# Last expert stage of a two-layer language-model tower: row transposes, a group's residual add and two stores moved to other places in the order

### Which function is being tuned?

```python
def _L1_ffn_ref(x, Wg, bg, W1, b1, W2, b2):
    gate_scores = jnp.einsum('bsd,ed->bse', x, Wg) + bg
    topk_scores, topk_idx = jax.lax.top_k(gate_scores, K)          # K = 2 of E = 8
    topk_probs = jax.nn.softmax(topk_scores, axis=-1)
    combine = jnp.sum(topk_probs[..., None] * jax.nn.one_hot(topk_idx, E, dtype=x.dtype), axis=-2)
    out = jnp.zeros_like(x)
    for e in range(E):
        h = jax.nn.relu(jnp.einsum('bsd,hd->bsh', x, W1[e]) + b1[e])
        y = jnp.einsum('bsh,dh->bsd', h, W2[e]) + b2[e]
        out = out + combine[..., e:e + 1] * y
    return out
...
h = h + _L1_ffn_ref(_layernorm(h, axis=-1), ...)
```

### What does the change do?

On TensorE the transposes of groups 2 and 3 move from behind the down products of steps 6 and 7 to behind the up products of steps 10 and 11, which stand ahead of the down products of steps 8 and 9; ScalarE copies them out after step 11, where it did so after step 9. The transpose back of group 0 now stands ahead of the second half's gate, and VectorE adds group 0 to the residual ahead of the routing, where it did so behind it. The plan of PSUM banks follows, and the transpose back and the gate share one pair, where each took a pair of its own. Of the last group's four stores two are issued by ScalarE, where all were issued by SyncE.

```diff
@@ plan_psum
-        if batch[-1] == 7:
+        if batch[-1] == 9:
             beside(("xm", 1, 2), ("xm", 1, 3))
-        if batch[-1] == 9:
-            beside(("gate", 1, 1))
+            beside(("at", 1, 0), ("gate", 1, 1))
...
-        if batch[-1] in (9, 17, 25):
+        if batch[-1] in (17, 25):
             beside(("at", 1, (batch[-1] - 9) // E))
@@ SyncE
-            def store(g):
+            def store(g, halves=(0, 1)):
                 taken(sp, ("at", 1, g))
-                for h in range(2):
+                for h in halves:
...
-            store(3)
+            store(3, (0,))
@@ ScalarE
-                if n == 9:
+                if n == 11:
                     turned_out(1, 2)
                     turned_out(1, 3)
...
+            taken(act, ("at", 1, 3))
+            for jb in range(2):
+                dst = out[4 * 3 + 2 + jb].rearrange("(j p) d -> p j d", p=P)
+                src = gsl(Hs, 3).rearrange("p (b j k d) -> p b j k d", b=2, j=2, k=2)[:, jb, :, 1, :]
+                act.dma_start(dst, src).then_inc(out_done, 16)
@@ VectorE
                 if n == 9:
+                    mixed(1, 0)
                     routed(1, 1)
                 if n == 11:
                     route_weights(1, 1)
-                if n == 9:
-                    mixed(1, 0)
@@ TensorE
                 if n + 1 < STEPS:
                     up(1, BATCHES[i + 1])
+                if n == 9:
+                    turn_stream(1, 2)
+                    turn_stream(1, 3)
                 down(1, batch)
...
-                if n == 7:
-                    turn_stream(1, 2)
-                    turn_stream(1, 3)
                 if n == 9:
+                    turn_back(1, 0)
                     gate(1, 1)
-                    turn_back(1, 0)
```

### Where does the old version spend its time?

One profiled execution on the slowest core, in us unless ns is written; L12 is line 12 of the kernel. 1 busy time (PEld: TensorE's weight loads), 2 busy tenths in 40 slices (PEclk: granted clock), 3 DMA queues, 4 the chain that ended last, 5 costly groups with the idle time before them and its releaser, 6 DMA issues.

```text
span 560.0 us, 8932 instructions
## 1 busy us (share of the span) xinstructions
PE 504.8 (90%) x3126; PEld 265.8 (47%) x3126; DVE 389.4 (70%) x954; ACT 369.9 (66%) x616; POOL 63.9 (11%) x82
## 2 busy tenths in 40 slices
PE   1998989999999999658999999999879998999995
PEld 0566686445433333445656655665543434333331
DVE  5868687876635756578999999999873375433444
ACT  0366736857567663448999999899847755576651
POOL 3000000400000000011432342233110000000000
PEclk9977988999999999779999999999999999999999
DMA  6930110322112221300000000000001312223221
GB/s 198 259 52 0 36 24 0 103 53 76 62 60 74 75 77 38 113 0 2 1 2 2 2 1 1 2 1 1 2 2 32 123 37 77 57 80 86 85 76 38
DMA packets 26300, 28.14 MB, mean 50 GB/s; under 512 B 11184, under 2 KB 16848, under 8 KB 26192
## 3 DMA queue, kind: packets, MB, share of 16 engines
q1 hardware_dynamic: 23952, 26.98, 16.6%
q10 hardware_dynamic: 2304, 0.58, 0.7%
HBM read 26.24 MB, written 1.31 MB: 49 GB/s over the span
## 4 chain that ended last, share of the span: by engine, by line
PE 69%; DVE 13%; ACT 11%; issue 3%; DMA 2%; SPq 1%; DVEq 0%; ACTq 0%
PE banks L1643 19%; PE banks L1655 18%; ACT Hd L821 6%; PE banks L1757 5%; PE banks L1835 4%; PE banks L1778 3%; PE banks L1814 3%; PE banks L1826 3%; DMA Ph<-in_itok 2%; PE banks L1479 2%; PE banks L1791 2%; PE banks L1566 1%; DVE Mm L1342 1%; DVE mom L976 1%; PE banks L1802 1%
## 5 line engine op out<-in xcount | busy, mean ns | idle before, releaser
L723 ACT ACTIVATE Hd<-banks,b1all 128x512 f32<-128x512 f32 x128 | 76.3, 702 | 38.8 <-PE banks L1643 38.7
L723 ACT ACTIVATE Ph<-banks,b1all 128x512 f32<-128x512 f32 x128 | 75.7, 703 | 30.2 <-PE banks L1643 30.2
L1201 DVE SCALAR_TENSOR_TENSOR Tmp<-banks,b2col,Wb 128x512 f32<-128x512 f32 x56 | 42.0, 750 | 76.0 <-PE banks L1655 74.9
L1643 PE MATMUL banks<-XT,w1m 64*128 64x512 f32 x256 | 62.2, 620 | 2.4 <-DVE Hs L1212 2.4
L1643 PE MATMUL banks<-Ph,w1m 64*128 64x512 f32 x256 | 61.6, 619 | 0.3 <-ACT Ph L709 0.3
L1655 PE MATMUL banks<-Hd,w2m 128*64 128x512 f32 x256 | 58.9, 599 | 0.0
L1655 PE MATMUL banks<-Ph,w2m 128*64 128x512 f32 x256 | 58.4, 598 | 0.0
L593 POOL TENSOR_TENSOR l1stat<-l1stat,power 128x8 f32<-128x8 f32 x28 | 46.2, 1649 | 2.3
L1643 PEld LDWEIGHTS banks<-XT,w1m 64*128 64x128 f32 x256 | 26.2, 190 | 31.7 <-issue 24.7
L1205 DVE TENSOR_TENSOR Rest<-Rest,Tmp 128x512 f32<-128x512 f32 x56 | 38.8, 692 | 1.9
L1643 PEld LDWEIGHTS banks<-Ph,w1m 64*128 64x128 f32 x256 | 25.9, 190 | 28.1 <-issue 24.5
(11 more groups left out here) (223 smaller groups left out, 861.1 us busy)
## 6 DMA issues: line engine op xcount, KB each, us to landing
Wb<-gate_rows SPq DMA_DIRECT2D x128, 128.0 KB, 2.9
Ph<-in_x SPq DMA_DIRECT2D x4, 512.0 KB, 9.1
Ph<-in_itok SPq DMA_DIRECT2D x4, 384.0 KB, 9.9
w1m<-in_w1e SPq DMA_DIRECT2D x1, 1028.0 KB, 18.7
w2m<-in_w2e SPq DMA_DIRECT2D x2, 512.0 KB, 13.9
w1m<-in_w1e SPq DMA_DIRECT2D x1, 1024.0 KB, 5.6
out<-Hs SPq DMA_DIRECT2D x16, 64.0 KB, 1.9
Hd<-in_w1all SPq DMA_DIRECT2D x1, 512.0 KB, 15.0
```

Source lines behind the costliest of these rows:

```text
L723: read(ac.activation(hidden_of(st)[:, k // 2, k % 2, :], ps(key)[:, :], func, bias=b1all[:, st.m, st.e, k // 2:k // 2 + 1]), key)
L1201: ve.scalar_tensor_tensor(dst, bank[st.down_bank][:, :], b2, Wb[:, st.t % RING, :], ALU.add, ALU.mult).then_inc(down_read, 1)
L1643: made(te.matmul(dst[:, :], w1m[hs, st.e, k // 2 * P:(k // 2 + 1) * P], operand[hs, gslice(st.g)], start=True, stop=True), key)
```

### How long did it take before?

| | before |
|---|---|
| median of 3 runs | 555.56 us (555.02 to 558.47) |
| profiled execution, its own time | 561.76 us |
| span of that execution in the trace | 560.0 us |
| TensorE matmul busy | 504.8 us (90%) |
| VectorE busy | 389.4 us (70%) |
| ScalarE busy | 369.9 us (66%) |
| GpSimd busy | 63.9 us (11%) |
| chain of waits that ended last | TensorE 69%, VectorE 13%, ScalarE 11%, issue 3%, DMA 2% |

### What did the forecast say?

TensorE was taken to bound the last stage, apart from two gaps. Closing them, 1.29 + 2.43 = 3.72 us, plus 0.94 us from stores gave 4.66 us; 555.56 - 4.66 = 550.9 us, range 549.2 to 553.2 us.

### Faster or slower?

Change in run time: -0.85%.

| | before | after |
|---|---|---|
| median of 7 runs each | 557.16 us (555.02 to 558.51) | 552.97 us (550.20 to 553.83) |
| ratio, 95% interval | | 0.9915 (0.9890 to 0.9939) |
| profiled execution, its own time | 561.76 us | 552.92 us |
| span of that execution | 560.0 us | 551.2 us |
| TensorE matmul busy | 504.8 us | 501.4 us |

The kernel is faster by 0.85%, which is 4.7 us of 557.16 us, with an interval from 3.4 to 6.1 us. The ratio is an estimate from the runs and not the quotient of the two medians, which differ by 4.19 us (0.75%); that lies within the interval too. The spans of the two profiled executions differ by more, 8.8 us, and the next rows say where.

A forecast was written before the change was run, and what follows sets the result against it.

The forecast's parts named there:

- two closed pauses of TensorE: Last stage, TensorE: both gaps close, 1.29 + 2.43 = 3.72 us, all on the path to the end, no work added.
- a shorter tail of stores: Kernel's end: with two of the last four stores on ScalarE's queue, the last starts two issues earlier, 0.94 us.
- The transposes' wait of 1.29 us for the layer norm: Transposes of groups 2 and 3: up products of steps 10 and 11 fill the gap, busy 3.70 us against 1.29 us.
- The wait of 2.43 us for a bank: Up products of step 13: the add, ahead of the routing, comes some 2 us before they want its bank; 2.43 us.
- The moved transposes were to find their banks free, just in time: Step 10's relus free the banks about 3.5 us after the up products start, just ahead of the transposes.
- the gate not to wait for the copies: Second half's gate: copies end well before the down products of steps 8 and 9 do, so no wait.

### Why was the prediction right?

The forecast was 550.9 us, faster by 4.66 us, as the sum of two closed pauses of TensorE and a shorter tail of stores. Measured were 552.97 us against 557.16 us, a ratio of 0.9915 (0.9890 to 0.9939), or 4.7 us; the two medians differ by 4.19 us. The time itself came out 2.07 us above the forecast, 1.60 us of it because the forecast started from 555.56 us, the median of three runs of the kernel before, which over seven runs is 557.16 us.

The main cause is that TensorE, which sets the pace of the last stage, no longer pauses between the down products of steps 6 and 7 and the up products of steps 18 and 19: that stretch went from 40.88 to 36.73 us, 4.15 us, and TensorE is busy through all of it. Each pause belongs to one part of the change:

- The transposes' wait of 1.29 us for the layer norm was to vanish behind the next up products. It did, and with the transposes put back alone it returned with 1.29 us, the stretch took 38.09 us, and nothing else in it changed. The place costs 1.36 us: the idle time, and 0.07 us more.
- The wait of 2.43 us for a bank, which VectorE freed only after 4 us of routing, was to vanish with the residual add ahead of the routing. It did; with the add put back alone behind the routing TensorE waited 2.90 us for the add, and the kernel took 556.84 us, as much as before (ratio 1.0001, 0.9972 to 1.0031). Of the 4.82 us by which the stretch was longer than with the full change, 3.17 us are that pause and the split of the up products, and 1.65 us are a lower clock that followed it and did not follow the shorter pause of before.
- The moved transposes were to find their banks free, just in time, and the gate not to wait for the copies. No wait shows at either; the copies ended 1.9 us ahead of the gate.
- The stores moved to a second queue were to give two issues of 471 ns, 0.94 us. This term was mis-sized: the end became 0.58 us shorter, and 0.63 us in a kernel where only the stores were moved. The step that failed was to count the saved issues as the gain: the four transfers of 64 KB share the same 16 DMA engines, which in the trace of before pause between the issues and afterwards are busy on end for 1.3 us. The Trainium skill, page "DMA: Bandwidth & Descriptors", section "Issuing engines are not separate DMA queues", says that DMAs begun on several engines run on the same 16 DMA engines and that only issue time is saved. The trace agrees: counted from the last transpose back, the last issue ended 0.91 us earlier (2.49 against 3.40 us), and from there to the end it took 0.33 us more (1.99 against 1.66 us).
- The pauses were sized by their idle time, 3.72 us, and gave 4.15 us. The up products of steps 12 and 13, split by the pause, took 6.34 us from start to start of the next work, and 3.64 us as one: 2.70 us for a pause listed with 2.43 us. The split itself cost 0.27 us; the first pause had 0.07 us of the same kind; and the transpose back and the gate took 0.09 us less in their new order (2.28 against 2.37 us). None of these was in the sum.

So two errors of about 0.4 us met, 0.36 us too much for the stores and 0.43 us too little for the pauses: 4.15 + 0.58 = 4.73 us against 4.66 us. That the pauses closed was foreseen for the right reason; that the sum fits to 0.1 us is luck. The medians alone could not have told the errors apart; with all four stores back on one queue the kernel took 552.16 us, within the noise of the full change. The stores' part is shown by the traces only, but by all six: the end took 4.43 to 4.50 us in the four kernels with two queues, and 5.06 and 5.12 us in the two with one.

That the profiled executions differ by 8.8 us in span is no further gain: 4.08 us of it lie ahead of the last stage, where the code is the same, and the kernel with only the stores moved, whose order is that of before, reached the up products of steps 6 and 7, further down in that stage, as early as the changed one (440.37 us against 441.17 us, and 445.24 us in the profiled execution of before). 3.05 us of the 4.08 us are there 58 us into the program, and part of them is the granted clock: the same 32 products took 8.43 us from 46.88 us on in the profiled execution of before, at a mean granted clock of 0.64, 7.10 us from 45.16 us on in that of the changed kernel, at 0.76, and 5.90 us from 46.04 us on with only the stores moved, at 1.00. What made the rest, and why the clock differed, stays open.

### What carries over to other kernels?

Where one engine sets the pace, list its idle times by what ended them, and look for work that is ready and can stand ahead of the wait: here the next batch's products in front of eight transposes that wait for a layer norm, and a short add in front of a 4 us routing that held a bank. Such a pause was worth a little more here than its listed idle time (1.36 us for 1.29, 2.70 us for 2.43), and more again where the clock fell behind it (1.65 us on top of 2.90). A sum of such terms can fit by luck, so look at each term in the trace. A second queue for the last stores gained issue time here only until the transfers themselves ran on end.

### What did the runs show of the hardware that was not expected?

With only the residual add put back behind the routing, the pause of TensorE was 2.90 us, 0.47 us more than in the kernel before, because the gate now stands behind the transpose back: the routing began 0.18 us after the up products of step 12 (466.07 against 465.89 us), where it began 0.30 us before them (472.10 against 472.40 us). That cost more than its length. The granted clock was 1.00 through the pause, 0.87 in the first 0.72 us of the products after it, and 0.50 for the next 3.1 us, the level of 1.2 GHz instead of 2.4 GHz; the products there took 1.65 us longer. In the kernel before, and in the one with only the stores moved, the pause at the same place was 2.43 and 2.42 us, and the granted clock was 1.00 in the products after it. So 0.47 us more of waiting came to 2.1 us more of time. What tips the clock between these two pauses no run here shows. The Trainium skill, page "TensorE: Matmul & The Clock Gate", section "What's actually happening", says that the gate sets the clock by how busy the engine has lately been; the trace agrees, with 1.00 before the pause and 0.50 after it.

One execution was traced, but the other runs of that kernel speak for a lower clock too. The ratio of 1.0001 is what the stretch (0.67 us longer than before) and the end (0.60 us shorter) add up to, and without the lower clock it would have been about 0.997, the lower bound of the interval. And 3.1 us at half the clock lower the mean granted clock over 555 us by 0.003: it was 0.974 at most in all ten runs of that kernel, while it reached 0.977 in 10 of the 23 runs of the kernel before beside them, in 4 of 10 with the transposes put back, and in 4 of 8 with the stores put back.
